# Full attentions: one of the two maxima ahead of the scores in some units of a half step

### What does this kernel compute?

```python
def _L2_attn_b_ref(x, W_qkv, b_qkv, W_out, b_out):
    ...
    q, k, v = jnp.split(qkv, 3, axis=-1)
    score = jnp.einsum('bhqd,bhkd->bhqk', q, k) / np.sqrt(HEAD_DIM).astype(np.float32)
    weights = jax.nn.softmax(score, axis=-1)
    context = jnp.einsum('bhqk,bhkd->bhqd', weights, v)
    context = jnp.transpose(context, (0, 2, 1, 3)).reshape(b, -1, EMB)
    out = jnp.einsum('bse,fe->bsf', context, W_out) + b_out
    return out
```

### Which lines change?

In the full attentions the first of a unit's two maxima is issued ahead of the unit's scores, instead of behind them, in every unit of `pair` 0 and in the last unit of a half step (unit 15, `pair` 1). The other maximum stays behind the scores. In the causal attention, and in units 1, 3, ... 13, the order is as before. The constant `TOGETHER`, which was 1, is gone, with no effect on what is issued. VectorE's and ScalarE's programs are not touched.

```diff
-            TOGETHER = 1
-            for m in range(0, issued(0, 0), TOGETHER):
-                maximum(m, m, TOGETHER)
+            for m in range(issued(0, 0)):
+                maximum(m, m)
             turn(0)
             for it in range(STEPS):
                 half = it % 2
                 for n, (kt, pair) in enumerate(units(half)):
+                    now = range(issued(it, n), issued(it, n + 1))
+                    ahead = 1 if not causal and (pair == 0 or n == len(units(half)) - 1) else 0
+                    for m in now[:ahead]:
+                        maximum(m, m + tails(it, n))
                     scores(it, n)
-                    for m in range(issued(it, n), issued(it, n + 1), TOGETHER):
-                        maximum(m, m + tails(it, n), TOGETHER)
+                    for m in now[ahead:]:
+                        maximum(m, m + tails(it, n))
```

### Where does the old version spend its time?

The page is one execution under the profiler, slowest core; times in us unless marked ns, Lnnn a source line. Parts: engine busy times, 40 slices in busy tenths (PEclk is TensorE's granted clock), DMA queues, the critical chain, the costliest instruction groups (busy, mean ns, idle before and its releaser), DMA issues. The chain is left out here.

```text
span 8844.3 us, 109130 instructions
## 1 busy us (share of the span) xinstructions
PE 7396.2 (84%) x38548; PEld 3103.3 (35%) x38548; DVE 5678.5 (64%) x8970; ACT 4435.6 (50%) x5608; POOL 440.1 (5%) x889
## 2 busy tenths in 40 slices
PE   6666888898688889939979595978888799899799
PEld 4442222343422224417644242422223333343344
DVE  6755888443488864428965453668886667554755
ACT  7873777534367763343333333337774255533132
POOL 0000000000100000001100000010000011100000
PEclk7786999999899999959989797979999889999999
DMA  0001000110100001001212020230001200022633
GB/s 11 1 1 45 17 18 12 39 37 23 35 23 19 16 28 38 32 7 61 70 39 67 19 68 4 66 64 19 16 12 48 83 20 19 23 88 69 159 88 97
DMA packets 279051, 353.86 MB, mean 40 GB/s; under 512 B 116032, under 2 KB 150976, under 8 KB 277248
## 3 DMA queue, kind: packets, MB, share of 16 engines
q1 hardware_dynamic: 278544, 347.24, 13.3%
HBM read 313.52 MB, written 31.98 MB: 39 GB/s over the span
## 5 line engine op out<-in xcount | busy, mean ns | idle before, releaser
L1251 DVE TENSOR_REDUCE a_halves<-a_ring 128x1 f32<-128x512 f32 (+3 forms) x3840 | 2305.7, 655 | 400.1 <-PE a_ring L1090 309.3
L1235 ACT ACTIVATE a_prob<-a_s_ps 128x1024 f32<-128x1024 f32 (+3 forms) x1920 | 1810.1, 981 | 722.7 <-PE a_s_ps L1127 706.6
L1090 PE MATMUL a_ring<-a_ks,a_qs 51*128 51x512 bf16 (+3 forms) x3840 | 1084.1, 383 | 180.6 <-DVE a_halves L1251 174.8
L519 ACT ACTIVATE m_gated<-m_gate_ps,m_ba 128x512 f32<-128x512 f32 x896 | 615.1, 687 | 1188.9 <-PE m_gate_ps L452 1138.7
L472 PE MATMUL m_out_ps<-m_hid,m_wd 128*128 128x512 f32 x2048 | 1039.7, 596 | 0.0
L1143 PE MATMUL a_o_ps<-a_prob,v 128*9 128x512 f32 (+3 forms) x7680 | 979.5, 592 | 2.9 <-ACT a_prob L1235 1.4
L1127 PE MATMUL a_s_ps<-a_qs,a_ks 51*128 51x512 bf16 (+3 forms) x3840 | 739.1, 377 | 118.6 <-ACT a_qs L1213 56.4
L660 DVE TENSOR_TENSOR m_hid<-m_gated,m_wide 128x512 f32<-128x512 f32 x512 | 354.3, 692 | 497.9 <-PE m_out_ps L472 488.6
L647 DVE SCALAR_TENSOR_TENSOR m_hid<-m_up_ps,m_bb,m_gated 128x512 f32<-128x512 f32 x384 | 288.2, 751 | 483.4 <-PE m_up_ps L457 403.2
L457 PE MATMUL m_up_ps<-xn,m_wb 128*128 128x512 f32 x1024 | 527.8, 597 | 25.7 <-DVE m_hid L647 25.7
L1127 PEld LDWEIGHTS a_s_ps<-a_qs,a_ks 51*128 51x128 bf16 x3840 | 185.1, 93 | 1022.5 <-ACT a_prob L1235 638.6
(11 more groups left out here) (463 smaller groups left out, 9294.8 us busy)
## 6 DMA issues: line engine op xcount, KB each, us to landing
m_wide<-m_in_dram SPq DMA_DIRECT2D x768, 128.0 KB, 2.9
m_wide<-m_in_dram SPq DMA_DIRECT2D x256, 256.0 KB, 3.2
s_cn<-c_rows SPq DMA_DIRECT2D x64, 512.0 KB, 3.6
heads<-i_part SPq DMA_DIRECT2D x192, 128.0 KB, 1.7
a_qs<-heads SPq DMA_DIRECT2D x768, 32.0 KB
a_ks<-heads SPq DMA_DIRECT2D x768, 32.0 KB
l_vs<-l_v_rows SPq DMA_DIRECT2D x64, 256.0 KB
l_gs<-l_g_rows SPq DMA_DIRECT2D x64, 256.0 KB, 8.3
```

Of the source, the lines that this page charges most:

```text
L519: nc.scalar.activation(gated[0:part, u % (2 if glu else HELD), :], gate_ps[0:part, u % 2, :], ACT.Silu if glu else ACT.Relu, bias=bias).th ...
L1090: mm = nc.tensor.matmul(ring[:, (use + i) % 3, 0:keys], qs[rows, g, pair, q * 128:(q + 1) * 128], ks[rows, g, pair, kh * TB:kh * TB + keys ...
L1235: nc.scalar.activation(prob[:, step % 4, 2 * pair:2 * pair + 2, off:TB], s_ps[:, use % 2, :, off:TB], ACT.Exp, scale=SCALE).then_inc(s.s_r ...
L1251: V.reduce_max(halves[:, q // 4, j * 4 + q % 4, kh:kh + 1], ring[:, use % 3, 0:keys], AX.X).then_inc(s.ring_read, 1)
```

### How fast was the old version?

| | |
|---|---|
| time before, median of 3 runs | 8834.35 us (8831.07 to 8842.26) |
| profiled execution: its time, its span | 8846.05 us, 8844.3 us |
| TensorE matmuls (PE), busy | 7396.2 us, 84% |
| VectorE (DVE), busy | 5678.5 us, 64% |
| ScalarE (ACT), busy | 4435.6 us, 50% |
| GpSimd (POOL), busy | 440.1 us, 5% |
| reductions of the maxima (L1251, 3840 in four attentions) | 2305.7 us busy, 400.1 us of idle time before them |
| exponentials (L1235, 1920) | 1810.1 us busy, 722.7 us idle before |
| mean granted clock of TensorE | 0.911 of full speed |

### What did the forecast say?

VectorE's work, nearly back to back, plus gaps waiting for maxima was taken to fill the half step. Gaps 1.0 plus 0.2 minus 0.2 gave 1.0 us, times 96 half steps: 8834 - 96 = 8738 us, range 8670 to 8800.

### Faster or slower?

Run time went down by 0.92%.

| | before | after |
|---|---|---|
| time, median | 8838.31 us (8831.07 to 8850.18, 4 runs) | 8759.56 us (8753.59 to 8767.43, 4 runs) |
| ratio to before, 95% interval | | 0.9908 [0.9892, 0.9923] |
| span of the profiled execution | 8844.3 us | 8753.9 us |
| one half step of a full attention | 24.22 us | 23.30 us |

What follows compares the result with a forecast made beforehand.

Steps and rivals of the forecast that it cites:

- The main cause: Plain key steps: fourth maximum waits 0.35 us for a bank, then 1.04 us of values, then scores, then a new maximum.
- five gaps of 0.20 us: VectorE's waits at most starts of a key step in a full attention; all five close, 1.0 us per half step.
- The gap after the sums: VectorE's 0.69 us wait after the sums in a half step; cut by 0.2 us.
- the 0.79 us gap near the end of the half step: Scores there wait for ScalarE's row copies (0.49 us), then an exponential (0.44 us); nothing counted as gained.
- 60 us more: Extra gain over the whole kernel if the 0.79 us gap closes too; not in the sum.
- The term of 0.2 us taken off for later scores and for maxima that no longer run side by side: Per half step, 0.2 us lost to scores reaching ScalarE later and maxima on two row groups no longer parallel.
- The strongest way to a slower kernel: ScalarE's chain sets the half step, two later scores cost 0.4 us, gaps only move: 8874 us; chance of slower 0.08.

### Why was the prediction right?

The forecast was 8738 us from a gain of 1.0 us per half step of a full attention, 96 us in all. The measured gain is 81 us by the ratio 0.9908 [0.9892, 0.9923], and 0.93 us per half step, 89 us, by the two traces. A half step is eight key steps of two units each; behind a key step's second unit come the values matmuls. The main cause is shown: behind the values matmuls the kernel before ran the scores first and only then a maximum, so that VectorE, which reads the maxima out of three banks, ran dry at the start of most key steps: the profile shows gaps of 0.20 us, and 0.88 us from one reduction to the next instead of 0.60. One maximum ahead of the scores takes nearly all of this away (0.66 us); a plain key step fell from 2.68 to 2.47 us. With only the maxima of units 0 to 10 put ahead the ratio was 0.9881 [0.9864, 0.9897]. With the values matmuls cut by a quarter in six of eight key steps and no maximum moved it was 0.9912 [0.9893, 0.9931], the same gain from the other term of the same loop. With the same number of maxima put ahead in the other units, where no values stand in front of them, it was 0.999 [0.998, 0.9999], with a half step as long as before (24.22 us).

Point by point:

- The forecast counted five gaps of 0.20 us, 1.0 us in all. Four of them closed and gave 0.80 us: 0.22 us each ahead of key steps 1, 2 and 5 and 0.15 ahead of key step 6. The fifth stands ahead of key step 0, behind the chain that runs through ScalarE at the end of the half step, and became 0.45 us. It should not have been counted.
- The gap after the sums was to fall by 0.2 us. It fell from 0.69 to 0.30, but its step (key step 2) got only 0.22 us shorter. A gap is not a step: the third reduction of that step, behind the sums on TensorE, now starts 0.15 us later, of which 0.07 is recorded as idle, too little to be listed.
- VectorE's recorded busy time rose from 21.47 to 21.64 us per half step, though its work is the same. Its records overlap by 0.08 us when nothing holds it, so the first 0.08 us of any wait count as busy; the new order has more places with such a short wait. That this is the whole reason is an inference from the starts and not tested.
- That the 0.79 us gap near the end of the half step gives nothing was right, and it was the step on which the sum hung: the forecast named 60 us more if it closed too (all of it, 0.79 us times 96, would be 76). In that stretch ScalarE works without a pause: exponential, row copies of 2.06 us, exponentials. With only the maxima of units 12, 14 and 15 put ahead the ratio was 1.0006 [0.9997, 1.0016], and the half step was 0.10 us longer. With the row copies halved on top of the change the stretch fell from 6.36 to 5.70 us and the ratio to 0.9829 [0.9813, 0.9846].
- The term of 0.2 us taken off for later scores and for maxima that no longer run side by side was too large. The exponential of unit 12 does start 0.21 us later, but 0.13 us comes back at the values behind unit 15, which leaves 0.09 us. So the sum 1.0 + 0.2 - 0.2 measured as 0.80 + 0.22 - 0.09 = 0.93 us: that it came so near is in part luck, a gap too many against a deduction too large. And the split pair costs TensorE nothing: from the first matmul of unit 0 to the scores of unit 1 it takes 1115.29 - 1114.85 = 0.44 us in the new order, and took 1127.02 - 1126.57 = 0.45 us in the old one. The Trainium skill, "TensorEngine Tiling (Array Packing)", section "Key Properties", has it that different tiles of the array can run their weight loads and matmuls in parallel; here a maximum on one half of the rows and a score matmul on the other do so, as two maxima did.
- The strongest way to a slower kernel was that ScalarE's chain sets the whole half step, so that scores that come later cost 40 us. The chain sets steps 6 and 7 alone, where it cost 0.09 us times 96, 9 us. So the maxima of units 12, 14 and 15 are better left behind their scores; by the half step (23.21 against 23.30 us) that is worth these 9 us, which the overlapping ratios do not confirm.

### What carries over to other kernels?

When one engine feeds another through a few banks, look at what the feeding engine does between two hand-overs, and put the next piece of feed first after its longest block; the rest can wait if its reader has slack. Count the gain by the length of the steps and not by the gaps of the fed engine: where its records overlap a gap shows too little of a wait or nothing of it (compare the starts), and near a chain that runs through a third engine a gap closes in one place and opens in another. Cut such a chain itself (here the row copies on ScalarE, worth 0.66 us per half step when halved) before more is reordered around it.

### What did the runs show of the hardware?

- Two matmuls of 512 columns on the two halves of TensorE's rows start together (3 to 7 ns apart) and last 0.38 us as a pair, 0.22 us from one pair to the next, even if they belong to different lines of the kernel and write different banks. Breaking up one such pair and making another left the time to the next unit as it was (0.44 and 0.45 us).
- They need not alternate in the program. A unit with a maximum ahead issues maximum, score, score, maximum on first, first, second and second half of the rows. The trace with the change has one score matmul start 7 ns after the maximum and the other 0.22 us later, together with the second maximum. The one that starts early must be that of the second half, since on one half the starts lie 0.22 us apart; so it ran ahead of the score issued before it.
- A VectorE reduction of 128x512 elements out of an accumulation bank is recorded with 0.68 us, while the next one starts 0.60 us after it when nothing holds it. A wait of up to 0.08 us between two of them does not show as idle time.
- A ScalarE copy out of the accumulation banks of 3 partitions took 1015 ns for 1024 elements and 590 ns for 512: 425 ns for 512 elements more, so about 165 ns are paid whatever the length. The Trainium skill, "VectorE: DVE Perf Modes", section "The TRN2 errata — SBUF-src ops pay a fixed extra latency per instruction", gives 172 + elements in cycles of 1.2 GHz for this kind. By an estimate from it that is 997 and 570 ns, 2 to 3% below the records.
- Cutting the values matmuls from 512 to 384 columns took 0.21 us from their stretch (0.98 to 0.77 us from their first to the next matmul), a little less than the quarter.
